# Four layers of attention and experts on eight cores: early layers filled with the third attention's key tiles, matmuls added in the gaps of TensorE, the tail of the keys reordered

## The chip, the cores and the metric

One Trainium2 chip, 8 of its cores. Each core runs the whole program for its own batch row (56 tokens, padded to 64 and held twice, as 128 rows); nothing is exchanged between cores. The metric is the device time in microseconds of the slowest core; the median over runs is compared.

## The reference

`x` is (8, 56, 256), the context `ctx` is (8, 1500, 256). Four layers follow one another, each an attention to the context and then a feed-forward with experts, both behind a layer norm and a gate:

```python
x = x + tanh(g_xattn[i]) * xattn_i(layernorm(x), ctx)     # i = 0..3
x = x + tanh(g_ffn[i])   * ffn_i(layernorm(x))
# xattn 0: softmax attention, 16 heads, clipped scores, mask, its own layer norm behind
# xattn 1: softmax attention, 4 key heads for 16 query heads, a slope times the distance
# xattn 2: linear attention: k = where(k > 0, k + 1, exp(k)); summary = k^T v over the 1500 keys; k_sum = sum of k
# xattn 3: every query sees the keys of all 8 batch rows (12000 keys); q, k, v and the softmax rounded to 8 bits
# ffn 0: 8 experts, best 2; ffn 1: 32 experts, best 8; ffn 2: 8 experts, best 2, and a shared one; ffn 3: 16, best 2, 2 shared
```

## The kernel before, in words

The program is written by hand, engine by engine: each stage is a class with a method for every engine (`tensor`, `scalar`, `vector`, `gpsimd`, `sync`), the methods are called in the order of the layers at the end of `build_program`, and each engine runs its list in that order. Nothing is planned: an instruction starts when the one before it on its engine is issued and its semaphores (`wait_ge`) have come. All DMAs are issued by SP, in one list.

The stages, with the names that the rest uses (the lines are those of the profile):

- **x0** (`Xattn0`, first attention). `Setup.sync` issues the whole context (`ctxT`, 1500 KB) first, then `x`, `ident`, the gates, `consts` and `pair_sum`; `early_loads` follows with `wk`, `bk` and the rest. TensorE makes the keys in 6 banks (L571), turns the norm, makes the queries (L623), then 12 tiles of 125 values (L576). The attention runs over 12 key tiles: `scores` (L585, a ring of two pairs of banks), a clip on VectorE (L685), an exponential on ScalarE (L657), `weigh` (L594). On TensorE `scores(n + 1)` stands ahead of `weigh(n)`. Behind it stand the denominator, the output projection (L614) and three projections of x1's keys (L777, and a float32 matmul with three partitions, L778); ScalarE's copies of those stand ahead of the next norm's root in its list.
- **f0, f1, f2, f3** (`Ffn`): 4, 16, 10 and 9 pairs of experts. Per pair: `up` (L323), the gate function on ScalarE (L381), a product on VectorE (L403), `turn` (L336), a copy on ScalarE (L387), `down` (L343). `LEAD` = 2: `turn(i)` stands behind `up(i + 2)`, `down(i)` behind `turn(i + 1)`. VectorE's chain of small routing steps (`route`) must be done before the first product. `Weights.sync` issues the pairs' weights into a ring of 9 slots (7 for f3); a slot is loaded again once its pair's `down` is done.
- **x1** (`Xattn1`): queries (L822), 24 matmuls whose maxima VectorE takes two banks at a time (L894), a shift (L835), then scores (L845), exponential (L880) and values (L852) over 12 tiles, output projection (L869).
- **x2** (`Xattn2`): for each of 12 tiles of keys a projection to k and v (L960, 8 records), on ScalarE a relu and an exponential, on VectorE a copy, a minimum and an addition, and `summarise` (L967), all of it behind x1 and f1 in every engine's list though it needs the context and `wkv` only. Then the output (L987, L992).
- **keys** (`Keys3`): the keys and values of all 96 tiles of the 8 rows, in 16 slabs of 6 tiles: projection (L1236), the scale of each head (L1365), whole steps as int16 (L1370) and as bfloat16 (L1371), back to float32 on GpSimd (L1346), turned by TensorE (L1246), and split into three bfloat16 parts (L1300, L1376, L1305, L1343) that SP stores to HBM (L1203). At the end VectorE makes the values' scale and two diagonal matrices (`vdiag`, L1399), TensorE spreads it (L1278) and `row_ready` is given.
- **x3** (`Xattn3`): 8 pairs of heads by 12 chunks of 1000 keys. A first pass takes maxima (`first`, L1518, and L1655 on VectorE), running `AHEAD` = 14 chunks ahead of the second pass (`second`, also L1518; exponential L1616 on ScalarE; transposes L1541; a copy L1667 or L1626; `weigh` L1552). The exponential of pair 0 waits for `bias_ready`, given when the maxima of its 12 chunks are there. The 14 maxima ahead begin after `row_ready`. The keys come back from HBM in slots of two chunks, three DMAs a slot (L1497).

`keep_busy(n, bank)` (L75) issues n matmuls of 512 columns whose result nobody reads; before, it is used in x3's end and at the start of f3 only.

## Time and profile before

| | us |
|---|---|
| median of 3 runs | 696.34 (695.78 to 714.79) |
| the profiled execution, its own time | 695.3 |
| its span on the slowest core (core 4) | 693.5 |
| spans of the eight cores | 683.1 to 693.5 |
| TensorE, VectorE, ScalarE, GpSimd busy | 597.8, 452.8, 389.8, 244.5 |

The span runs from the first to the last instruction of a core; 1.8 us of the execution lie around it. Busy times are of the slowest core. Every number below is of that core. The granted clock is the share of 2.4 GHz that TensorE was given in a stretch: 1.00 is 2.4 GHz, 0.50 is 1.2 GHz, anything between is a mean of the two.

### The profile page before, as it was taken

The page shows a single profiled execution, that of the slowest core. Times are in us where ns is not written, and L with a number is a line of the kernel's source. Part 1 is how long each engine was busy: PE and PEld are TensorE (multiplying, and loading weights), DVE is VectorE, ACT ScalarE, POOL GpSimd, SP SyncE. Part 2 cuts the span into 40 slices and gives each one's busy share as a digit, 9 for nine tenths or more (in the row PEclk, how much of TensorE's full clock was granted, in tenths as well). Part 3 has the DMA queues.
Part 4 walks back from the last instruction along what each step waited for, and adds up shares of the span by engine and source line. Part 5 has one row for each costly group of instructions (what it writes and reads, how often), then busy time and mean ns, then how long its engine had stood idle before and what let it go on. Part 6 is the DMA issues. An engine that isn't in the chain of part 4 may idle for free.

```text
span 693.5 us, 11536 instructions; the slowest of 8 cores (683.1 to 693.5 us)
## 1 busy us (share of the span) xinstructions
PE 597.8 (86%) x4213; PEld 314.7 (45%) x4213; DVE 452.8 (65%) x796; ACT 389.8 (56%) x649; POOL 244.5 (35%) x228
## 2 busy tenths in 40 slices
PE   1986868869797789899999999728999999998897
PEld 0555344335386444444444444322455555554443
DVE  1254546123255436898989899868799999997351
ACT  2225150553244355677777777530688888888921
POOL 2000000000000000454544545442688988889500
PEclk9999877778999699999999999955799999999999
DMA  8893022004960021253645445266233434438203
GB/s 221 254 235 78 0 74 64 1 1 122 242 158 0 16 106 50 84 179 131 199 135 176 158 153 180 104 141 200 73 109 110 114 112 113 113 110 268 79 1 95
DMA packets 52310, 82.52 MB, mean 119 GB/s; under 512 B 7368, under 2 KB 39084, under 8 KB 52254
## 3 DMA queue, kind: packets, MB, share of 16 engines
q1 hardware_dynamic: 52254, 81.78, 40.9%
q8 instruction: 34, 0.56, 0.4%
q14 instruction: 22, 0.18, 0.1%
HBM read 63.27 MB, written 18.49 MB: 118 GB/s over the span
## 4 chain that ended last, share of the span: by engine, by line
PE 59%; DVE 27%; ACT 5%; DMA 4%; issue 4%; SPq 1%; ACTq 0%; DVEq 0%
PE banks L1518 12%; PE banks L1236 9%; PE banks L1541 7%; DVE k_whole L1370 5%; DVE k_scale L1365 4%; PE banks L323 3%; PE banks L960 3%; DVE x_largest L1655 3%; PE banks L343 3%; PE banks L1552 3%; DMA w_down<-in_f_w_down 2%; DVE k_rest L1376 2%; PE banks L1246 2%; DVE x_largest L894 2%; PE banks L576 2%
## 5 line engine op out<-in xcount | busy, mean ns | idle before, releaser
L1236 PE MATMUL banks<-k_wkv,k_ctx 128*125 128x512 f32 x384 | 170.4, 593 | 1.3 <-ACT banks L1287 1.3
L1616 ACT ACTIVATE x_steps<-banks,x_bias,q_pair_scale 128x1000 uint16<-128x1000 f32 x96 | 113.7, 1185 | 45.3 <-PE banks L1518 42.6
L1655 DVE TENSOR_REDUCE x_largest<-banks 128x1 f32<-128x500 f32 x192 | 121.3, 671 | 9.1 <-PE banks L1518 9.0
L1346 POOL TENSOR_TENSOR k_k<-k_scale,k_whole 125x1536 f32<-125x1536 f32 x16 | 44.9, 2806 | 230.5 <-DVE k_whole L1371 230.5
L1518 PE MATMUL banks<-x_kS,q_qS 96*128 96x500 bf16 x384 | 122.7, 401 | 3.5 <-DVE x_largest L1655 1.6
L1236 PEld LDWEIGHTS banks<-k_wkv,k_ctx 128*125 128x125 f32 x384 | 69.5, 187 | 78.8 <-issue 78.3
L1641 POOL TENSOR_TENSOR x_v_steps<-values,k_row 125x256 f32<-125x256 f32 x96 | 68.6, 726 | 33.5 <-DVE values L1678 31.6
L1646 POOL TENSOR_SCALAR values<-x_v_steps 125x256 bf16<-125x256 f32 x72 | 77.0, 1070 | 6.3
L1343 POOL TENSOR_TENSOR k_part<-k_rest,k_part 128x750 bf16<-128x750 f32 x32 | 50.0, 1563 | 59.2 <-ACT k_part L1305 53.2
L1541 PE MATMUL banks<-ident,x_steps 128*128 128x128 bf16 x768 | 59.3, 220 | 7.0 <-ACT x_r8T L1626 2.4
L1541 PEld LDWEIGHTS banks<-ident,x_steps 128*128 128x128 bf16 x768 | 47.7, 98 | 21.4 <-issue 15.1
L1294 ACT ACTIVATE k_k<-banks 125x512 f32<-125x512 f32 x48 | 28.7, 598 | 50.5 <-PE banks L1236 50.5
L1287 ACT ACTIVATE banks<-k_bkv 125x1024 f32<-125x1024 f32 x48 | 49.4, 1031 | 3.5 <-PE banks L1225 2.9
L1518 PEld LDWEIGHTS banks<-x_kS,q_qS 96*128 96x128 bf16 x384 | 32.4, 99 | 37.8 <-DVE x_largest L1655 10.7
L1667 DVE CAST x_r8T<-banks 125x896 bf16<-125x896 uint16 x64 | 39.6, 618 | 14.7 <-PE banks L1541 14.4
L1357 DVE TENSOR_REDUCE k_row<-values 125x256 f32<-125x1536 f32 x16 | 45.6, 2850 | 0.0
L1246 PE MATMUL banks<-ident,k_k 125*128 125x125 f32 x192 | 28.2, 286 | 17.1 <-DVE k_rest L1376 17.1
L323 PE MATMUL banks<-w_in,xnT 128*64 128x192 f32 (+2 forms) x288 | 37.4, 400 | 4.5 <-DMA w_down<-in_f_w_down 4.4
L1365 DVE TENSOR_REDUCE k_scale<-k_k 125x96 f32<-125x1536 f32 x16 | 28.1, 1753 | 17.9 <-ACT values L1295 17.7
L1246 PEld LDWEIGHTS banks<-ident,k_k 125*128 125x128 f32 x192 | 22.7, 148 | 37.5 <-issue 37.2
L403 DVE SCALAR_TENSOR_TENSOR h<-banks,w_pair,act_g 128x96 f32<-128x96 f32 (+2 forms) x39 | 12.2, 322 | 41.9 <-ACT act_g L381 41.8
L387 ACT ACTIVATE hT<-banks 96x128 f32<-96x128 f32 (+2 forms) x39 | 10.7, 274 | 48.8 <-PE banks L336 48.8
(277 smaller groups left out, 837.1 us busy)
## 6 DMA issues: line engine op xcount, KB each, us to landing
k_parts<-k_part SPq DMA_DIRECT2D x48, 375.0 KB, 3.2
x_kS<-k_parts SPq DMA_DIRECT2D x144, 125.0 KB, 2.6
k_ctx<-in_all_ctxT SPq DMA_DIRECT2D x16, 750.0 KB, 5.1
w_in<-in_f_w_in SPq DMA_DIRECT2D x20, 384.0 KB
w_down<-in_f_w_down SPq DMA_DIRECT2D x20, 192.0 KB
w_in<-in_f_w_in SPq DMA_DIRECT2D x10, 352.0 KB
w_in<-in_f_w_in SPq DMA_DIRECT2D x6, 512.0 KB
w_down<-in_f_w_down SPq DMA_DIRECT2D x10, 176.0 KB
```

The source lines that it names most:

```text
L323: last = nc.tensor.matmul(self.up_ps[i % self.UP_RING][t * TP:(t + 1) * TP], P.xnT[:, c, t * TP:(t + 1) * TP], w_in[:, t, c, 0:2 * F], sta ...
L1236: last = nc.tensor.matmul(self.kv_ps[t // 2 % self.PAIR_RING][:, t % 2, :], self.ctx[s % self.CTX_RING][:, c, j * KP:(j + 1) * KP], self.w ...
L1246: last = nc.tensor.transpose(self.turn_ps[:, j // 3, (j % 3) * KP:(j % 3 + 1) * KP], self.k[s % self.K_RING][:, j, h * 128:(h + 1) * 128], ...
L1287: nc.scalar.activation(self.kv_ps[q % self.PAIR_RING], self.bkv[0:KP].unsqueeze(1).broadcast_to([KP, 2, 2 * D]), ACT.Copy).then_inc(self.s ...
L1343: nc.gpsimd.tensor_tensor(self.part[2][:, h], self.rest[h][:], self.part[1][:, h], ALU.subtract).then_inc(self.part2_done, 1)
L1365: link(nc.vector.tensor_reduce(self.scale[r][:], self.heads(self.k[s % self.K_RING][:]), X_AXIS, ALU.max, apply_absolute_value=True))
L1518: return nc.tensor.matmul(bank, self.queries.qS[:, g // self.NC, :], slot[:, at:at + KC], start=True, stop=True)
L1541: last = nc.tensor.transpose(self.turn_ps[:, i, :], bits[:, i * KP:i * KP + 128], P.ident16[:])
L1616: nc.scalar.activation(self.steps[g % 2][:, 0:self.CHUNK].rearrange("p (k n) -> p k n", k=2), self.score_ps[g % 2], ACT.Exp, bias=self.bia ...
L1641: nc.gpsimd.tensor_tensor(self.v_steps[g % 2][:], self.keys.v32[:, c * self.TILES:(c + 1) * self.TILES, p * 2 * HD:(p + 1) * 2 * HD], self ...
L1646: nc.gpsimd.tensor_scalar(self.v8[:, c * self.TILES:(c + 1) * self.TILES, p, :], self.v_steps[g % 2][:], ROUND, -ROUND, ALU.add, ALU.add)\
L1655: nc.vector.tensor_reduce(self.largest[:, p % 2, 2 * c + k:2 * c + k + 1], self.first_bank(g, k), X_AXIS, ALU.max).then_inc(self.max_done, 1)
```

## The change

- **Start.** `first_loads` issues `wk`, the first 500 columns of the context and `bk` ahead of everything; the other 1000 columns follow the constants (`second_loads`). The keys' banks are made third by third. `pair_sum` joins the loads awaited before the queries.
- **x0.** A third pair of score banks; `scores(n + 2)` ahead of `weigh(n)`. The weights of f1 are issued only when x0's last `weigh` is done. x1's three-partition matmul takes bfloat16 operands of four partitions.
- **x2's tiles** 0 to 7 of 12 are projected, taken and (0 to 3) exponentiated earlier, through one bank: tile 0 in f0, 1 to 3 in x1, 4 to 7 in f1, where six half projections stand at pairs 9 to 14. `summarise` accumulates onto a bank that ScalarE has cleared. ScalarE takes k and v (three activations a tile), and the two additions per tile (`fk`, `fsum`) go to GpSimd. Only tiles 8 to 11 are projected in x2.
- **Fillers.** `keep_busy` stands around norms, routing, shifts and output projections of x0, x1, x2 and the feed-forwards; other banks are used so that they are free.
- **Ffn.** `LEAD` goes from 2 to 3.
- **Keys' tail.** The last slab's order on each engine is changed: maxima of chunks 0 and 1 stand between the last slab's steps, its bfloat16 cast and `vdiag` go to ScalarE, the slots 0 to 4 and the second pair's first are loaded between the last stores, and the last slab's first part has a buffer of its own.
- **x3.** Chunks 0 to 2 are scored within the keys; the 14 maxima ahead are taken in the order 0 to 9, 12, 13, 10, 11; fillers stand between; `second(0)` follows them all. The parts lie in HBM so that a slot is one DMA of 96 rows instead of three of 32.

```diff
+    def clear_sums(self, columns):
+
+        n = columns // 128
+        self.nc.scalar.activation(self.ps[:, 7, 0:columns].rearrange("p (n c) -> p n c", n=n), self.ident[:].unsqueeze(1).broadcast_to([128, n, 128]), ACT.Copy, scale=0.0)
...
-        sp.dma_start(P.ctxT[:], P.dram["own_ctxT"].rearrange("(c p) t -> p c t", p=128)).then_inc(P.ctx_loaded, 16)
...
+        if ffn.k == 1:
+            sp.wait_ge(self.x0.pv_done, KN)
...
-    UP_BANKS, LEAD = (0, 1, 7, 5), 2
+    UP_BANKS, LEAD = (0, 1, 4, 5), 3
+    BRIDGES, ROUTE_BRIDGE = ((0, 2, 0), (2, 2, 3), (10, 2, 3), (12, 3, 3)), 4
     UP_RING = len(UP_BANKS)
+    LATE_WEIGHTS = 9
...
+        if x2:
+            for w in range(2):
+                x2.project(pe, x2.EARLY_EXP * k, w)
+        if k == 1:
+            x2.summarise(pe, x2.EARLY_EXP - 2)
...
+            if k == 1 and self.LATE_WEIGHTS <= i < self.n // 2:
+                at = i - self.LATE_WEIGHTS
+                if at < 2 * (x2.EARLY - x2.EARLY_EXP - 1):
+                    x2.project(pe, x2.EARLY_EXP + 1 + at // 2, at % 2)
+                else:
+                    x2.summarise(pe, x2.EARLY_EXP - 1)
             if i < self.n // 2:
                 up(i)
+            if i == self.LEAD and not self.biased:
+                P.keep_busy(self.ROUTE_BRIDGE, 3)
...
+        P.keep_busy(2, 3)
         pe.wait_ge(P.acc_ready, k + 1)
...
+            if k == 1 and i in (1, 2):
+                (x2.take_k, x2.take_v)[i - 1](act, x2.EARLY_EXP)
+            at = i - self.LATE_WEIGHTS
+            if k == 1 and at in (0, 2, 4):
+                x2.take_k(act, x2.EARLY_EXP + 1 + at // 2)
+                x2.take_v(act, x2.EARLY_EXP + 1 + at // 2)
...
+        if k == 0:
+            x2.take_k(act, 0)
+            x2.take_v(act, 0)
+            act.wait_ge(P.acc_ready, 1)
+            P.clear_sums(256)
...
+        self.score_ps = [P.ps[:, b:b + 2, :] for b in (3, 5, 1)]
...
+    def first_loads(self, sp):
+
+        P, dram = self.P, self.P.dram
+        sp.dma_start(self.wk[:], dram["x0_wk"].rearrange("(c p) n -> p c n", p=128)).then_inc(self.wk_loaded, 16)
+        ctxT = dram["own_ctxT"].rearrange("(c p) t -> p c t", p=128)
+        sp.dma_start(P.ctxT[:, :, 0:KC], ctxT[:, :, 0:KC]).then_inc(self.wk_loaded, 16)
+        sp.dma_start(self.bk[:], dram["x0_bk"]).then_inc(self.wk_loaded, 16)
+
+    def second_loads(self, sp):
+
+        P, ctxT = self.P, self.P.dram["own_ctxT"].rearrange("(c p) t -> p c t", p=128)
+        sp.dma_start(P.ctxT[:, :, KC:], ctxT[:, :, KC:]).then_inc(P.ctx_loaded, 16)
+        sp.dma_start(P.pair_sum[:], P.dram["pair_sum"]).then_inc(self.loaded, 16)
...
-                h, c3 = u // 3, u % 3
+                h, c3 = u % 2, u // 2
+                if u == 2:
+                    pe.wait_ge(P.ctx_loaded, 16)
...
-            wait(pe, self.clip_done, n - 1)
+            wait(pe, self.clip_done, n - 2)
...
+        scores(1)
         for n in range(KN):
-            if n + 1 < KN:
-                scores(n + 1)
+            if n + 2 < KN:
+                scores(n + 2)
             weigh(n)
+        P.keep_busy(3, 1)
...
+        P.keep_busy(1, 7)
         next_layer.project(pe, 1)
...
-        nc.tensor.matmul(P.ps[:, 1 + c3, 0:KC], self.k_pick[:], self.k_rows[:, keys], start=False, stop=True).then_inc(self.proj_done, 1)
+        nc.tensor.matmul(P.ps[:, 1 + c3, 0:KC], self.k_pick[:].bitcast(BF16), self.k_rows[:, keys].bitcast(BF16), start=False, stop=True).then_inc(self.proj_done, 1)
...
-        slot, k = u // 2 % 4, u % 2
+        slot, k = u // 2 % 3, u % 2
...
@@ Xattn1.tensor
+        for w in range(2):
+            x2.project(pe, 1, w)
         self.norm.tensor(pe)
...
+        P.keep_busy(2, 0)
         pe.wait_ge(self.q_taken, 1)
...
+        pe.wait_ge(self.max_done, self.THIRDS * self.G - 3)
+        for w in range(2):
+            x2.project(pe, 2, w)
+        for n in range(2):
+            x2.summarise(pe, n)
+        pe.wait_ge(self.max_done, self.THIRDS * self.G - 2)
+        P.keep_busy(2, 0)
...
         pe.wait_ge(self.pick_ready, 1)
...
@@ Xattn1.scalar
+        x2.exponential(act, 0)
+        for n in (1, 2):
+            x2.take_k(act, n)
+            x2.exponential(act, n)
+            x2.take_v(act, n)
...
+        act.wait_ge(self.num_done, 1)
+        P.clear_sums(256)
+        x2.take_k(act, 3)
+        x2.exponential(act, 3)
+        x2.take_v(act, 3)
...
@@ Xattn2
+    EARLY, EARLY_EXP, RING = 8, 4, 8
...
+    def project(self, pe, n, w):
+
+        P, nc = self.P, self.P.nc
+        if n == 0:
+            pe.wait_ge(self.loaded, 16 * self.N_LOADS)
+        if n < self.EARLY:
+            wait(pe, self.v_taken, n)
+            wait(pe, self.k_taken, n)
+        else:
+            pe.wait_ge((self.k_taken, self.v_taken)[w], n - 1)
+        for c in range(KT):
+            last = nc.tensor.matmul(self.kv_bank(n, w), P.ctxT[:, c, n * KP:(n + 1) * KP], self.wkv[:, c, w * D:(w + 1) * D],
+                                    start=(c == 0), stop=(c == KT - 1), skip_group_check=True)
+        last.then_inc(self.k_done if w == 0 else self.v_done, 1)
...
+        for n in range(self.EARLY + 1, KN):
+            for w in range(2):
+                self.project(pe, n, w)
+            for m in (2 * n - 14, 2 * n - 13):
+                self.summarise(pe, m)
+        self.summarise(pe, KN - 2)
+        P.keep_busy(4, 0)
...
+    def take_k(self, act, n):
...
+        nc.scalar.activation(self.pos[:, r], self.kv_bank(n, 0), ACT.Relu)
+        nc.scalar.activation(self.fk[:, r], self.kv_bank(n, 0), ACT.Relu, scale=-1.0).then_inc(self.k_taken, 1)
...
+        self.exponential(act, self.EARLY_EXP, self.EARLY - self.EARLY_EXP)
+        for n in range(self.EARLY, KN):
+            self.take_k(act, n)
+            self.exponential(act, n)
+            self.take_v(act, n)
...
+        nc.gpsimd.memset(self.fsum[:], 0.0).then_inc(self.fsum_done, 1)
+        for n in range(KN):
+            r = n % self.RING
+            pool.wait_ge(self.exp_done, self.exps(n))
+            nc.gpsimd.tensor_tensor(self.fk[:, r], self.fk[:, r], self.pos[:, r], ALU.add).then_inc(self.fk_done, 1)
+            if n < KN - 1:
+                pool.wait_ge(self.fk_done, n + 1)
+                pool.wait_ge(self.fsum_done, n + 1)
+                nc.gpsimd.tensor_tensor(self.fsum[:], self.fsum[:], self.fk[:, r], ALU.add).then_inc(self.fsum_done, 1)
...
@@ Keys3.sync
+        s = self.SLABS - 1
+        x3.sync_first(sp, range(x3.IN_CTX))
+        store(s - 1, (0, 1))
+        x3.sync_first(sp, range(x3.IN_CTX, x3.FIRST_SLOTS))
+        store(s - 1, (2,))
+        store(s, (0,))
+        sp.wait_ge(self.turn_done, 2 * self.SLABS)
+        x3.load(sp, x3.NEXT_SLOT)
+        store(s, (1, 2))
...
@@ Keys3.tensor
+        turn(s - 1, 0)
+        pe.wait_ge(self.kv_taken, self.PAIRS)
+        P.keep_busy(9, 5)
+        turn(s - 1, 1)
+        pe.wait_ge(self.queries.qS_ready, 1)
+        for g in range(2):
+            for k in range(2):
+                x3.first(pe, g, k)
+        turn(s, 0)
+        P.keep_busy(2, 5)
...
+            x3.first(pe, 2, k)
+        P.keep_busy(2, 5)
+        turn(s, 1)
...
@@ Keys3.scalar
+        first_part(s - 1, 0)
+        second_part(s - 1, 0)
+        first_part(s - 1, 1)
+        act.wait_ge(self.last_steps, 1)
+        nc.scalar.activation(self.steps[s % 2], self.whole[s % 2][:], ACT.Copy).then_inc(self.last_steps, 1)
+        second_part(s - 1, 1)
+        first_part(s, 0)
+        act.wait_ge(self.diag_done, 1)
+        for h in range(2):
+            last = nc.scalar.activation(self.vdiag[:, h, :], P.ident[:], ACT.Copy, scale=self.vinv[:, h:h + 1])
+        last.then_inc(self.diag_done, 1)
+        first_part(s, 1)
+        second_part(s, 0)
+        act.wait_ge(self.row_done, 1)
+        nc.scalar.activation(self.row[:], self.vscale_ps[0:KP, 256:256 + D], ACT.Copy).then_inc(self.row_ready, 1)
+        second_part(s, 1)
...
@@ Keys3.vector
+        scales(s)
+        rest(s - 1, 0)
+        steps(s)
+        rest(s - 1, 1)
+        largest(s)
...
+        x3.maxima(dve, 0)
...
-            last = nc.vector.tensor_scalar(self.vdiag[:, h, :], P.ident[:], self.vinv[:, h:h + 1], None, ALU.mult)
-        last.then_inc(self.diag_done, 1)
-        dve.wait_ge(self.row_done, 1)
-        nc.vector.tensor_copy(self.row[:], self.vscale_ps[0:KP, 256:256 + D]).then_inc(self.row_ready, 1)
+        nc.vector.reciprocal(self.vinv[:], self.v_scale[:]).then_inc(self.diag_done, 1)
+        rest(s, 0)
+        x3.maxima(dve, 1)
+        rest(s, 1)
...
@@ Xattn3
+    FIRST_ORDER = list(range(NC - 2)) + [NC, NC + 1, NC - 2, NC - 1]
+    NEXT_SLOT = NC // SLOT
+    FIRST_SLOTS, IN_CTX, EARLY = 5, 3, 3
...
-            sp.dma_start(self.kS[r][x * 2 * HD:(x + 1) * 2 * HD, :],
-                         self.keys.kT_dram[x, p * 2 * HD:(p + 1) * 2 * HD, c * self.CHUNK:(c + self.SLOT) * self.CHUNK]).then_inc(self.k_loaded[r], 16)
-
-    def sync_first(self, sp):
+        sp.dma_start(self.kS[r], self.keys.kT_dram[p * 2 * HD:(p + 1) * 2 * HD, :, c * self.CHUNK:(c + self.SLOT) * self.CHUNK].rearrange("d x t -> (d x) t")).then_inc(self.k_loaded[r], 16)
...
+        for g in self.FIRST_ORDER[self.EARLY:]:
...
             for k in range(2):
+                P.keep_busy(2 - k, 5)
                 first(g, k)
-            if g >= self.AHEAD - 2:
-                second(g - self.AHEAD + 2)
+        P.keep_busy(4, 5)
+        for g in range(2):
+            second(g)
```

## Rows read from the trace of the kernel before

**Rows 1.** The chain of waits by engine, the page's part 4

```profile
PE 59%; DVE 27%; ACT 5%; DMA 4%; issue 4%; SPq 1%; ACTq 0%; DVEq 0%
```

**Rows 2.** Stretches: us; PE, PEld, DVE, ACT, POOL busy (count); PEclk; DMA share; GB/s

```profile
14.00:42.00 28.00, 26.53 (x86) 15.62 (x88) 8.20 (x32) 5.92 (x11) 1.08 (x2) 1.00 0.90 247
...
89.00:103.50 14.50, 11.05 (x60) 6.27 (x60) 6.35 (x28) 6.99 (x18) 0.00 (x0) 0.74 0.31 79
103.50:155.40 51.90, 40.95 (x281) 19.09 (x281) 18.89 (x26) 19.06 (x30) 0.00 (x0) 0.73 0.10 25
...
229.50:250.50 21.00, 19.72 (x137) 12.09 (x138) 6.61 (x29) 5.85 (x23) 0.00 (x0) 0.77 0.31 101
...
446.00:493.00 47.00, 27.30 (x83) 10.94 (x84) 36.13 (x57) 12.37 (x18) 18.96 (x16) 0.55 0.54 148
```

**Rows 3.** The start, order of time: start, us, what, [idle before and its releaser]

```profile
14.04 11.87 PE L571 MATMUL banks<-ctxT,x_wk 128*128 128x500 f32 x24 [14.04 <-DMA x_bk<-in_x_bk]
```

**Rows 4.** DMA issues of the first 16 us (KB each, us from issue to landing)

```profile
ctxT<-in_own_ctxT SPq DMA_DIRECT2D x1, 1500.0 KB, 9.3
...
x_bk<-in_x_bk SPq DMA_DIRECT2D x1, 1.0 KB, 8.4
```

**Rows 5.** A step of x0's loop, chain of waits (start, us, what)

```profile
45.67 0.98 PE banks L585 x8
...
46.67 1.10 DVE x_clipped L685
...
47.80 1.14 ACT x_probs L657
```

**Rows 6.** Output projections of x1 and of x3, chain of waits

```profile
148.25 3.71 PE banks L869 x16
...
663.89 1.04 PE banks L1604 x8
```

**Rows 7.** ScalarE in x1's attention, in order of time

```profile
126.67 2.66 ACT L880 ACTIVATE x_probs<-banks,x_ebias,x_escale 125x448 f32<-125x448 f32 x4 [23.18 <-PE banks L845]
...
132.51 11.86 ACT L880 ACTIVATE x_probs<-banks,x_ebias,x_escale 125x448 f32<-125x448 f32 x18 [0.62 <-PE banks L845]
```

**Rows 8.** TensorE in f1, behind a load

```profile
183.86 0.87 PE L323 MATMUL banks<-w_in,xnT 128*64 128x192 f32 x8 [0.72 <-DMA w_down<-in_f_w_down]
```

**Rows 9.** x2's loop and its end, in order of time

```profile
211.06 1.89 PE L960 MATMUL banks<-x_wkv,ctxT 128*125 128x256 f32 x8
...
213.23 1.89 PE L960 MATMUL banks<-x_wkv,ctxT 128*125 128x256 f32 x8
...
218.64 1.34 PE L967 MATMUL banks<-x_vx,x_fk 125*128 125x129 f32 x8 [0.89 <-DVE x_fk L1030]
```

**Rows 10.** GpSimd's and VectorE's costliest groups, the page's part 5

```profile
L1655 DVE TENSOR_REDUCE x_largest<-banks 128x1 f32<-128x500 f32 x192 | 121.3, 671 | 9.1 <-PE banks L1518 9.0
...
L1641 POOL TENSOR_TENSOR x_v_steps<-values,k_row 125x256 f32<-125x256 f32 x96 | 68.6, 726 | 33.5 <-DVE values L1678 31.6
```

**Rows 11.** The keys' tail and x3's start, chain of waits

```profile
455.67 4.21 DMA k_parts<-k_part
...
465.92 3.04 DVE k_vdiag L1399 x2
...
471.62 11.80 DVE x_largest L1655 x20
```

**Rows 12.** ScalarE's exponentials at x3's start

```profile
487.13 1.18 ACT L1616 ACTIVATE x_steps<-banks,x_bias,q_pair_scale 128x1000 uint16<-128x1000 f32 x1 [21.12 <-PE banks L1518]
...
496.30 1.19 ACT L1616 ACTIVATE x_steps<-banks,x_bias,q_pair_scale 128x1000 uint16<-128x1000 f32 x1 [0.63 <-PE banks L1518]
```

**Rows 13.** DMA issues, the page's part 6

```profile
k_parts<-k_part SPq DMA_DIRECT2D x48, 375.0 KB, 3.2
x_kS<-k_parts SPq DMA_DIRECT2D x144, 125.0 KB, 2.6
```

**Rows 14.** TensorE in f3, behind the last load

```profile
684.44 1.08 PE L323 MATMUL banks<-w_in,xnT 128*64 128x256 f32 x8 [0.77 <-DMA w_down<-in_f_w_down]
```

More of the change, by code:

```diff
@@ L964, in summarise @@
[L964 to L970 removed]
+        for w in range(2):
+            self.project(pe, self.EARLY, w)
         self.norm.tensor(pe)
@@ L1741, in build_program @@
             x1.allocate_values()
[L1742 to L1744 removed]
+            x0.next_values_taken, x1.den_pick, weights.x0 = x1.v_taken, x0.den_pick, x0
+            x0.allocate()
+            x1.allocate(x2)
+            x2.allocate()
         with ExitStack() as P.region:
```

403 lines of the change are left out of this document (202 added, 201 removed).

## The prediction

> **What bounds the kernel now.** I read the share of each engine in the chain of waits first, then cut the span into its stages, and then read each stage in order of time. The chain lies on TensorE for 59% and on VectorE for 27% [rows 1]: no single engine carries the kernel, each stage has its own bound. The reader is to see in the stretches that the early layers are chains, not work [rows 2]: from 103.5 to 155.4 TensorE's granted clock is 0.73, a mean of 2.4 and 1.2 GHz, in f2 0.77, and in the keys' tail with x3's start (446 to 493) it is 0.55 with TensorE busy 27 of 47 us. At the very start TensorE waits 14.04 us for a load [rows 3]. The long stages, the keys (250 to 446) and x3's steady part (493 to 658), are 361 us and the change touches neither loop but for its loads. So all of its effect lies in some 330 us.
>
> **The sum, part by part**, against the profiled execution's 695.3 us (span 693.5 and 1.8 around it).
>
> *Start, -6.5.* `bk` is issued at 5.57 and lands 8.4 us later behind 1500 KB of context, which takes 9.3 us itself [rows 3, 4]. At the 247 GB/s at which the loads run once they flow [rows 2], 1500 KB are 6.1 us, so 3.2 us are latency. After: 769 KB ahead, 3.1 us, plus 3.2, plus the issue at 0.74: TensorE starts at about 7.1 instead of 14.04. The rest of the context (1996 KB in all) is there at 0.74 + 3.2 + 8.1 = 12.0, the third bank needs it at about 12. The loads awaited before the queries (3735 KB) land at about 19, TensorE wants them at 19. Two near ties, so I take 6.5 of 6.9; ends -3 and -7.5.
>
> *x0's loop, -5.5.* A tile takes 1.95 us on average, because scores (0.98), clip (1.10), exponential (1.14) and `weigh` (0.60) of tile n + 2 follow `weigh(n)`: 3.92 us for two tiles [rows 5]. With three score banks the same chain serves three tiles (1.3 us each), and the bound becomes TensorE, 0.98 + 0.60 = 1.6. Twelve tiles at 1.6 in place of 28 us with the lead-in of 3.4: 22.5, so -5.5. A stall of 2.4 us near 57 us, which the chain puts down to issue, is in the 28 and not in the 22.5; if it stays the term is -3.5, which is one end, the other is -7 (1.45 us a tile). f1's first weights (five pairs, 2.9 MB, 12 us at 247 GB/s) are now issued behind x0's last `weigh`, near 57 us, and are there near 70, long before f1; SP has only f1's later pairs behind them, which wait for f0 anyway.
>
> *x0's end and f0, -2.1.* Three float32 matmuls of three partitions become bfloat16 (1.10 us to about 0.3, x0's end in order of time). ScalarE's copy of the third projection ended at 87.28 and the norm's root, ready at 84.56, stood behind it: 1.1 us sooner, with a clearing activation of 0.5 already counted against it. In f0 (clock 0.74 [rows 2]) four `up` at full clock take 0.87 each in place of 1.37, less a filler of 0.85 us: -1.0. Ends 0 and -4.
>
> *x1, -6.5.* The output projection takes 3.71 us for 16 records, 0.23 each; in x3's end, behind fillers, the same shape takes 1.04 for 8, 0.13 each [rows 6]. At full clock it saves 1.8, the query matmuls (16 records, 3.68) 1.6, the first scores 1.1, the shift 0.5. The first six exponentials take from 126.67 to 132.51, the next 18 take 0.66 each [rows 7]: at full clock 1.9. Sum 6.9; against it some 0.4 for fillers in front of work that is ready. x2's tiles 1 to 3 (1.73 us of TensorE each) lie where TensorE waits for VectorE: behind the update of x, beside the last three maxima (3.3 us), beside the reciprocal. ScalarE is idle for 23 us there [rows 7], its twelve activations hide. Ends 0 (cold clock, below) and -8.
>
> *f1, +0.8.* From pair 10 on the pairs come at the pace of their loads, 2.4 us, TensorE waits 0.72 a pair [rows 8]. A half projection is 0.87, six of them stand there: +0.15 each, 0.9. `LEAD` 3 adds one `turn` and `down` behind the last `up`, +0.75; the last pairs' waits and a faster router give back 0.8. The first `down` comes no later, since the first product (VectorE's routing chain) is later than four `up`s. If the cover is gone it is 5.2 us. Ends 0 and +4.
>
> *x2, -14.5.* The loop is 2.17 us a tile, 12 tiles, ends at 219.98 [rows 9]. After, tiles 8 to 11 remain for TensorE: about 10.5 us from 194.3, to 203.3 with the pending `summarise`. Late next is GpSimd: its additions of tiles 4 to 7 wait for one exponential that ends at 193.3. An addition of 125x256 from SBUF has its nearest row at 726 ns [rows 10]; 15 of them are 10.9 us, 204.2, and 0.4 of waits; then `summarise(11)` and the four small sums, 1.1: 205.7, so -14.2. The output projection at full clock gives -0.9, fillers and the extra relu cost 0.6. Ends -10 (additions at 1.07 us, GpSimd's other row) and -16.
>
> *f2, -2.7.* 21 us at a clock of 0.77 [rows 2]. The first product is ready at 234.9 by VectorE's chain, cold or not; after it the cold `turn`, `up` and `down` of two pairs go, 1.6 us, and with four `up`s done the tail is 1.1 shorter. Ends 0 and -3.5.
>
> *Keys' tail and x3's start, -8.2.* Before, the chain is: parts' store 4.21, two diagonal matrices 3.04, then 24 maxima of 0.59 to 0.67 of which 20 are one piece of 11.80 [rows 10, 11], and the first exponential at 487.13 [rows 12]. The store goes (own buffer), `vdiag` goes to ScalarE, and VectorE becomes the bound from end to end: its own instructions from 446.7 to the last of four early maxima and the last split are 15.6 us and 1.5 of waits, 463.8; 24 more maxima are 14.2 to 16.1, extras 1.5: first exponential at about 481, -6.1. The next four exponentials took 9.17 us at half clock [rows 2, 12]; VectorE's pace (two maxima, two thirds of a copy) is 1.8: 7.1, so -2.1. SP: one 375 KB store takes 3.2 us, a 125 KB load 2.6 [rows 13]; slots 0 to 4 and the second pair's first are issued ahead of stores that nobody awaits before slot 5; slot 5 waits for the last store, lands at about 474 and is wanted at 476. The dearer end: VectorE waits there. Ends -2 (slot or clock late) and -12.
>
> *f3, +1.7.* Its eighth and ninth pairs are loaded once the first `down` is done, and TensorE waits 0.77 us for the last [rows 14]. Here `up` is 1.24 us and routing is short, so a fourth `up` ahead of the first `turn` makes that `down`, and the load, 0.9 later, and one more `turn` and `down` stands behind the last `up`: 0.8. Ends 0 and +3.
>
> Sum: -6.5 - 5.5 - 2.1 - 6.5 + 0.8 - 14.5 - 2.7 - 8.2 + 1.7 = -43.5: 651.8. The execution stands 1.0 below the median shown, so **652.8**.
>
> **A rule against it.** Two tensor_scalar of 128x128 on VectorE took 3.04 us [rows 11] beside two GpSimd subtractions of 1.5 us each; the same shape takes 0.28 in x2. The Trainium skill (SBUF — State Buffer, "SBUF: two separate sides") says that VectorE and GpSimd hold a shared port pair as a lock for a whole instruction, the other blocking. By this rule, which the trace bears out, the additions moved to GpSimd hold up VectorE's short steps: the lock rival below.
>
> **The rivals.**
> (a) *The clock isn't held.* For: in x1 TensorE is busy 41 of 52 us and still has 0.73 [rows 2]. Against: behind fillers the records are 0.13 us [rows 6]. Without it x1's 6.5, f0's 1.0, f2's 2.7, x2's 0.9 and 2.0 in x3 are lost: 652.8 + 13.1 = 665.9.
> (b) *The tail gives nothing:* slot 5 or the cast on ScalarE comes late and the wait is moved only. For: ties of 2 us. 652.8 + 8.2 = 661.0.
> (c) *The lock:* GpSimd's additions fall beside f1's routing and x2's products, four steps held up by 0.73 us: 652.8 + 3 = 655.8.
> (d) *Slower: one DMA a slot starves x3.* In the steady part a slot serves two chunks, 3.6 us. If a load of 96 rows moved through fewer engines and one slot followed another every 5.0 us, 43 slots would cost 43 x 1.4 = 60: 713. It turns slower than before at 43.5 / 43 = 1.0 us over the pace, 4.6 us a slot. Against: a 375 KB store as one DMA takes 3.2 us [rows 13], and nine slots overlap.
> (e) *The filling does nothing,* x2's early tiles cost in x1 and f1 what they save: 652.8 + 14 = 666.8. For: f1 has 0.72 us a pair only [rows 8]. Against: x1's idle places.
>
> **The numbers.** Forecast 0.52 (its own range 645 to 660), (a) 0.15, (b) 0.12, (c) 0.12, (d) 0.02, (e) 0.07. The range reaches from 643 to 669, which takes in (a), (b), (c), (e) and the ends of the large terms together; below it lies 0.1, above it 0.1 (pairs of rivals, and (d)). A difference of 2% is 13.9 us and about what a measurement can tell from none. Faster by over 2% is under 682.4, which only (d) or three rivals together miss: 0.96; within 2% 0.02; slower 0.02.
>
> **What would show it.** Right: TensorE's first matmul near 7 us; x0's tiles at 1.6; clock near 1.00 in x1 and f2; x2 from the update of x to the next in 23 us instead of 37, with GpSimd the releaser of its last `summarise`; first exponential of x3 35 us after the last projection of the keys instead of 41; f3 1 to 2 us longer. Wrong: a start released by the second context load, `k_taken` or `v_taken` as a releaser in f1, a slot's load as releaser of `first`, or an x3 pace above 1.8 us.

## The result, and the profile after

The changed kernel takes 0.9492 of the time before (95% interval 0.9461 to 0.9524): against the 696.34 us above that is 661.0 us, 35 us less, where 652.8 were forecast. In eight of its ten executions, and in some of the kernel before, some cores ran at a lower clock, in the profiled one in the keys' stage (medians over all executions: 679.31 us, before 698.01), so the ratio and the stages below leave those out, and runs e5 to e8, on a chip where every execution was so (before too, 713.79), are compared stage by stage. In a later set of runs on another chip the same kernel came to 0.9484 (0.9449 to 0.9519, run e9).

Stages, medians over the cores, from one update of `x` to the next (eight cores before, six after):

| stage | before | after | change | forecast |
|---|---|---|---|---|
| first matmul | 12.75 | 7.09 | -5.7 | start: -6.5 |
| to the first scores | 27.90 | 28.86 | +1.0 | (in it) |
| x0, from its scores | 39.69 | 33.67 | -6.0 | x0 and f0: -7.6 |
| f0 | 16.80 | 13.43 | -3.4 | (in it) |
| x1 | 51.79 | 44.85 | -6.9 | -6.5 |
| f1 | 36.89 | 40.49 | +3.6 | +0.8 |
| x2 | 37.20 | 22.35 | -14.9 | -14.5 |
| f2 | 22.73 | 21.55 | -1.2 | -2.7 |
| keys, to the last projection | 194.56 | 194.57 | 0.0 | 0 |
| tail, to the first exponential | 40.59 | 37.63 | -3.0 | -6.1 |
| x3, to its end | 178.62 | 176.04 | -2.6 | -2.1 |
| f3 | 24.63 | 26.34 | +1.7 | +1.7 |

The changes add up to some -37; the slowest core gained 35. The forecasts start from the rows of core 4, the slowest before, and on that core some stages were longer than in the median: its first matmul went from 14.04 to 7.38, x0 from 42.06 to 33.99, f2 from 24.46 to 22.65, the tail from 41.55 to 39.78.

The start of the changed kernel on core 4, the core of [rows 3], as waits of TensorE (what waited, for what; us in total, times, longest):

```profile
PE banks L616 <- DMA x_bk<-in_x_bk: 7.4, 1, 7.4
```

and one line of the view of the keys' matmuls by what their engine waited for there:

```profile
  DMA ctxT<-in_own_ctxT: 0.8, 1
```

The first bank starts at 7.38 instead of 14.04, as worked out. The second context load was called a near tie, and is late by 0.8 us: most of the +1.0 behind it.

x0's loop, chain of waits on core 0 (start, us, what):

```profile
47.94 0.53 PE banks L639 x32
48.48 0.95 PE banks L630 x8
49.43 0.53 PE banks L639 x32
```

Where [rows 5] go from TensorE to VectorE to ScalarE and back, TensorE now follows itself: 1.48 us a tile, 0.1 less than the 1.6 worked out.

x1 to f2 and the tail on core 0, windows as in [rows 2] (us; busy PE, PEld, DVE, ACT, POOL; granted clock; DMA share; GB/s). The lines are x0's loop with its end, x1, f1, x2, f2 and the tail:

```profile
39.44:73.96 34.52, 29.04 (x514) 18.77 (x515) 22.74 (x33) 16.32 (x18) 0.00 (x0) 0.90 0.53 126
87.62:132.46 44.84, 42.15 (x325) 20.92 (x324) 18.89 (x27) 23.89 (x46) 5.75 (x8) 1.00 0.15 42
132.46:172.95 40.49, 38.28 (x269) 22.12 (x268) 10.66 (x42) 14.89 (x53) 0.00 (x0) 1.00 0.71 170
172.95:195.30 22.35, 21.04 (x128) 15.41 (x127) 5.62 (x20) 11.73 (x28) 10.72 (x15) 1.00 0.40 98
195.30:216.87 21.57, 20.40 (x159) 11.38 (x156) 8.72 (x37) 7.57 (x27) 0.00 (x0) 1.00 0.28 97
411.45:446.53 35.08, 24.79 (x112) 11.12 (x112) 31.28 (x51) 10.49 (x16) 18.30 (x16) 0.90 0.73 187
```

On this core the clock is 2.4 GHz through x1 and f2, where [rows 2] had 0.73 and 0.77. That is not so everywhere: in x1 five of the eight cores have 1.00 and take 44.8 us, three have 0.89 and take 46.7 to 47.0. In run e9, the same kernel, seven of eight have 0.89, and x1 takes 46.7 in the median, 5.1 us less than before and not 6.9. Its core 2:

```profile
80.10:126.82 46.72, 44.03 (x325) 22.79 (x324) 18.98 (x27) 23.92 (x46) 5.78 (x8) 0.89 0.16 38
```

x1's output projection, in order of time on core 0, takes 1.95 us against 3.71 [rows 6]:

```profile
129.99 1.95 PE L934 MATMUL banks<-x_wo,x_oT 128*64 128x256 f32 x16 [0.35 <-DVE x_oT L979]
```

f1, TensorE in order of time on core 0:

```profile
151.86 0.87 PE L335 MATMUL banks<-w_in,xnT 128*64 128x192 f32 x8
152.67 0.31 PE L348 MATMUL banks<-ident,h 128*96 128x128 f32 x1
152.91 0.65 PE L355 MATMUL banks<-w_down,hT 96*64 96x256 f32 x4
154.40 1.13 PE L1043 MATMUL banks<-x_wkv,ctxT 128*125 128x256 f32 x4 [0.83 <-ACT x_feature_v L1106]
155.45 0.87 PE L335 MATMUL banks<-w_in,xnT 128*64 128x192 f32 x8
```

(L1043 x4 is a half projection, L335 `up`, L348 `turn`, L355 `down`.) A pair without a half projection takes 1.48 us, with one 2.69, and ahead of the third and the fifth of the six TensorE waits another 0.8 for ScalarE, which copies the tile's values (`take_v`, its signal `v_taken`). The wait for a load, 0.72 us in [rows 8], is gone in all of f1.

x2's end, chain of waits on core 0:

```profile
184.37 0.70 POOL x_feature L1142
185.07 0.07 issue
185.14 0.72 POOL x_feature_sum L1146
185.86 0.69 POOL x_feature L1142
186.55 0.04 issue
186.59 0.71 PE banks L1052 x4
```

and the last `summarise`, in order of time:

```profile
188.08 0.52 PEld L1052 LDWEIGHTS banks<-x_feature_v,x_feature 125*128 125x128 f32 x4 [0.40 <-POOL x_feature L1142]
```

GpSimd releases the last `summarise` and the one before it, as forecast. The tail, waits on core 0, tail of 35.1 us:

```profile
POOL k_part L1497 <- DMA k_parts<-k_part: 7.6, 1, 7.6
...
PE banks L1683 <- DMA x_kS<-k_parts: 6.1, 2, 4.7
```

its DMA issues from 412 to 434 us (KB each, median us from issue to landing):

```profile
k_parts<-k_part SPq DMA_DIRECT2D x6, 375.0 KB, 6.1
x_kS<-k_parts SPq DMA_DIRECT2D x6, 375.0 KB, 7.9
```

and on core 1, tail of 39.9 us:

```profile
POOL k_part L1497 <- DMA k_parts<-k_part: 9.4, 1, 9.4
PE banks L1683 <- DMA x_kS<-k_parts: 8.1, 2, 5.0
```

TensorE's `first` waits for slots' loads (slot 0's and slot 5's), GpSimd for a store: the sign that the prediction gave for this step going wrong. f3, waits of TensorE on core 0:

```profile
PE banks L335 <- DMA w_down<-in_f_w_down: 1.7, 2, 1.2
```

### The profile page after: what moved, and what is told of

Its sections match the earlier page's. It is cut to its first block, busy times and chain, and to the rows that moved or that the text cites. A ratio compares the mean times of both kernels' runs of the same rounds, so it can differ in the third digit from the quotient of the medians.

```text
span 678.1 us, 11703 instructions; the slowest of 8 cores (648.2 to 678.1 us)
## 1 busy us (share of the span) xinstructions
PE 625.6 (92%) x4343; PEld 325.8 (48%) x4343; DVE 435.1 (64%) x754; ACT 395.8 (58%) x677; POOL 261.1 (38%) x252
## 4 chain that ended last, share of the span: by engine, by line
PE 64%; issue 17%; DVE 7%; DMA 5%; POOL 3%; ACT 3%; SPq 1%; ACTq 0%; POOLq 0%; DVEq 0%
PE banks L1361 26%; PE banks L1683 12%; PE banks L1715 7%; PE banks L1371 3%; PE banks L1726 3%; DMA k_parts<-k_part 2%; PE banks L621 2%; PE banks L335 2%; PE banks L75 2%; PE banks L630 1%; PE banks L355 1%; DMA ctxT<-in_own_ctxT 1%; POOL x_feature L1142 1%; POOL x_feature_sum L1146 1%; PE banks L616 1%
## 5 line engine op out<-in xcount | busy, mean ns | idle before, releaser
L1361 PE MATMUL banks<-k_wkv,k_ctx 128*125 128x512 f32 x384 | 196.6, 668 | 1.3 <-ACT banks L1424 1.3
L1792 ACT ACTIVATE x_steps<-banks,x_bias,q_pair_scale 128x1000 uint16<-128x1000 f32 x96 | 113.6, 1183 | 39.6 <-PE banks L1683 37.0
L1683 PE MATMUL banks<-x_kS,q_qS 96*128 96x500 bf16 x384 | 116.9, 383 | 10.5 <-DMA x_kS<-k_parts 8.5
L1361 PEld LDWEIGHTS banks<-k_wkv,k_ctx 128*125 128x125 f32 x384 | 78.0, 210 | 93.1 <-issue 92.6
L1715 PEld LDWEIGHTS banks<-ident,x_steps 128*128 128x128 bf16 x768 | 46.8, 97 | 22.0 <-issue 13.0
L1522 DVE TENSOR_REDUCE k_scale<-k_k 125x96 f32<-125x1536 f32 x16 | 28.0, 1753 | 39.5 <-ACT values L1432 39.4
L1683 PEld LDWEIGHTS banks<-x_kS,q_qS 96*128 96x128 bf16 x384 | 32.1, 98 | 39.9 <-issue 11.1
L1844 DVE CAST x_r8T<-banks 125x896 bf16<-125x896 uint16 x64 | 39.6, 619 | 15.0 <-PE banks L1715 14.8
L75 PE MATMUL banks<-ident 128*128 128x512 bf16 x164 | 47.4, 395 | 0.0
L1142 POOL TENSOR_TENSOR x_feature<-x_feature,x_feature_pos 125x256 f32<-125x256 f32 x12 | 8.8, 734 | 96.6 <-ACT x_feature L1112 96.6
L435 DVE SCALAR_TENSOR_TENSOR h<-banks,w_pair,act_g 128x96 f32<-128x96 f32 (+2 forms) x39 | 12.2, 322 | 45.8 <-ACT act_g L402 45.7
L1371 PEld LDWEIGHTS banks<-ident,k_k 125*128 125x128 f32 x192 | 25.6, 156 | 27.4 <-issue 25.5
```

The lines of the kernel that those rows point to most:

```text
L75: self.nc.tensor.matmul(self.ps[:, bank, :], self.ident16[:], self.ident16[:].unsqueeze(1).broadcast_to([128, 4, 128]), start=True, stop=True)
L1361: last = nc.tensor.matmul(self.kv_ps[t // 2 % self.PAIR_RING][:, t % 2, :], self.ctx[s % self.CTX_RING][:, c, j * KP:(j + 1) * KP], self.w ...
L1371: last = nc.tensor.transpose(self.turn_ps[:, j // 3, (j % 3) * KP:(j % 3 + 1) * KP], self.k[s % self.K_RING][:, j, h * 128:(h + 1) * 128], ...
L1683: return self.P.nc.tensor.matmul(bank, self.queries.qS[:, g // self.NC, :], slot[:, at:at + KC], start=True, stop=True)
L1715: last = nc.tensor.transpose(self.turn_ps[:, i, :], bits[:, i * KP:i * KP + 128], P.ident16[:])
L1792: nc.scalar.activation(self.steps[g % 2][:, 0:self.CHUNK].rearrange("p (k n) -> p k n", k=2), self.score_ps[g % 2], ACT.Exp, bias=self.bia ...
```

## The experiments

**e1, no fillers.** Every added `keep_busy` goes.

```diff
-    BRIDGES, ROUTE_BRIDGE = ((0, 2, 0), (2, 2, 3), (10, 2, 3), (12, 3, 3)), 4
+    BRIDGES, ROUTE_BRIDGE = ((0, 0, 0), (0, 0, 3), (0, 0, 3), (12, 3, 3)), 4
...
-        P.keep_busy(2, 0)
```

> Leaves out every filler matmul that the change added (those that the kernel before had stay); the numbers are for undisturbed cores against the changed kernel's stages (x1 44.9 us, f0 13.4, f2 21.6, x2 22.4, last projection of the keys to the first exponential 37.8). Theory: the fillers hold TensorE's clock where the early tiles leave gaps. Then the granted clock falls under 0.85 in x1 and f2, x1 takes 50 to 51 us, f0 14.4, f2 23 to 24, x2 23, and the whole is 10 to 13 us longer (ratio to before 0.964 to 0.968). Rival: the early tiles of the next layer alone fill the gaps. Then all stages stay within 1 us and the ratio stays at 0.949.

Ratio 0.9518 (0.9407 to 0.9628). Medians: x1 45.7 (44.4 to 47.0), f0 13.6, f1 40.4, x2 24.2, f2 22.2, x3 177.6. The windows of x1, x2 and f2 on core 0:

```profile
83.45:130.41 46.96, 43.55 (x318) 22.74 (x318) 18.89 (x27) 23.14 (x44) 5.41 (x8) 0.93 0.12 32
170.85:194.51 23.66, 18.65 (x104) 15.13 (x102) 5.62 (x19) 11.85 (x28) 10.73 (x15) 0.81 0.32 89
194.51:216.64 22.13, 19.33 (x142) 12.13 (x142) 8.71 (x38) 7.78 (x27) 0.00 (x0) 0.82 0.28 95
```

Neither theory: against the changed kernel's medians the fillers are worth 1.9 us in x2, 1.6 in x3 and 0.6 in f2. In x1 nothing is shown: 45.7 is 0.8 more than in the first runs, but e3, e4 and e9, with all fillers, have 46.7 to 46.8, so x1 keeps most of its clock without them. f2 runs at 0.82 here and is only 0.6 longer; on three other cores it has 0.69 and takes 27 us. In the tail the granted clock is 0.54 to 0.62 on all cores, against 0.83 to 0.90 with fillers, and the median of 37.1 is no longer: the tail does not hang on TensorE's clock.

**e2, LEAD 2** in all expert layers: `UP_BANKS, LEAD = (0, 1, 4, 5), 2`.

> LEAD back from 3 to 2 in all four expert layers, the fourth up bank stays. Theory: f1 is 3.6 us longer because the six half projections (1.1 us each) are more than the 3.3 us of load waits that stood there, and because with LEAD 3 ScalarE's takes run one pair late, so that TensorE waits twice 0.8 us for v_taken. Then f1 goes from 40.5 to 38 to 39 us with no wait for v_taken in it, f3 from 26.3 to 24.6 (one load chain and one turn and down less behind the last up), and f0 and f2 get 0.7 longer each (one up more behind the first product). In sum -2.5. Rival: f1's 3.6 us are the tiles' work alone and LEAD plays no part there: f1 stays above 39.7. Second rival: f3's 1.7 us come from somewhere else than LEAD: f3 stays at 26.3.

Ratio 0.9469 (0.9395 to 0.9542), the same as the changed kernel within the error. f0 13.6, f1 39.4 on all cores, f2 22.1, f3 25.3. In f3 TensorE has one wait on core 0, and it is not for a load:

```profile
PE banks L348 <- DVE h L435: 0.4, 1, 0.4
```

f1's two waits for `v_taken` went too, but it waits 0.7 us longer for its first product (1.3 instead of 0.6): -1.1, not -2. LEAD costs f3 1.0 of its 1.7 us in the median; the best core has 24.7, as before the change.

**e3, takes one pair earlier** in f1's ScalarE list:

```diff
-            if k == 1 and at in (0, 2, 4):
+            if k == 1 and at in (-1, 1, 3):
```

> In f1 ScalarE takes the three late tiles one pair earlier in its own order (at pairs 8, 10 and 12 instead of 9, 11 and 13), LEAD stays 3. Theory: TensorE's two waits of 0.8 us for v_taken come from ScalarE's order alone: they vanish, and f1 goes from 40.5 to 38.9 us; the pairs with a half projection keep the pace of 2.69 us. Rival: ScalarE then blocks on v_done ahead of the hT copy that TensorE wants next, and the wait only moves to down: f1 stays at 40.5 or grows.

f1 38.76 to 38.78 on all eight cores, no wait for `v_taken`: the theory. The one execution took 654.73 us.

**e4, two score banks in x0** (the ring that `scores` and the clip go round has two again).

```diff
-            wait(pe, self.clip_done, n - 2)
+            wait(pe, self.clip_done, n - 1)
...
-            if n + 2 < KN:
-                scores(n + 2)
+            if n + 1 < KN:
+                scores(n + 1)
```

> x0's score banks back from three to two (scores of tile n+1 ahead of weigh(n)), all else of the change stays. Theory: the third bank made the whole of x0's gain: a tile goes from 1.48 back to about 1.95 us, x0 (scores to update of x) from 33.9 to 39.5 us, TensorE waits for the exponential in each tile. Rival: a part of the gain came from taking f1's weight loads out of the loop (they now wait for x0's last weigh): then x0 gets only some 3 us longer, to 37.

x0 38.9 us, +5.2 (37.5 to 39.2); ratio 0.9525 (0.9454 to 0.9596). Two tiles in the chain of waits on core 0:

```profile
46.95 0.60 PE banks L639 x32
47.55 0.98 PE banks L630 x8
48.53 0.02 issue
48.55 1.10 DVE x_clipped L734
49.66 0.02 issue
49.68 1.14 ACT x_probs L705
50.82 0.04 issue
50.87 0.60 PE banks L639 x32
```

3.92 us for two tiles, the step of before: the third bank made 5.2 of x0's 6.0.

**e5, thin tiles.** e1's kernel, with tiles 1 to 7 projected in 8 columns; it leaves out the other 248 of their 256 columns, and its output is not the reference's:

```diff
+            columns = 8 if 0 < n < self.EARLY else D
```

> The kernel without the added fillers, and the seven early tiles 1 to 7 of the x2 layer are projected with 8 columns in place of 256, so that they cost TensorE next to nothing in x1 and f1; all waits, takes and summaries stay. (It leaves out most of the keys and values of these tiles.) Theory: with the fillers gone x1 still took 45.7 us because the tiles themselves hold the clock. Then without both the granted clock of x1 falls to 0.75 to 0.85 and x1 takes 49 to 52 us although it has 5 us less to do; f1 loses the six half projections (6.4 us) and both waits, gets its load waits back, and takes 36 to 37 us. Rival: something else holds the clock in x1 (the bfloat16 matmuls at x0's end, the new order): then x1 has the tiles' 5 us less on TensorE, of which some lies on its path, and takes 42 to 45 us.

x1 takes 54.0 us (52.4 to 55.6), more than the theory's 49 to 52 and more than the 51.8 before the change; f1 38.1 on three cores, 42.8 to 49.3 on five. x1 and f1 on core 0:

```profile
83.49:139.07 55.58, 51.97 (x316) 27.73 (x317) 19.02 (x27) 23.86 (x45) 5.74 (x8) 0.59 0.10 26
139.07:177.21 38.14, 35.66 (x258) 22.55 (x259) 10.66 (x42) 15.03 (x52) 0.00 (x0) 0.90 0.71 176
```

and f1 on core 6:

```profile
137.47:186.77 49.30, 47.29 (x256) 27.87 (x257) 10.67 (x42) 15.02 (x52) 0.00 (x0) 0.64 0.63 159
```

On core 0 the clock in x1 falls to 0.59, with 5 us less to do. Where no fillers stand, the tiles hold it, in x1 and in f1, so moving x2's work forward pays twice. Whether the fillers alone would hold it was not run. How much f1 would take without the tiles at full clock stays open: the thin tiles' takes still cost the two waits of 0.8, and core 0's clock was 0.90.

**e6 to e8, the tail.** e6: the turn of the last slab and of `vmax` ahead of `first`. e7: a buffer of its own for the third part of the last slab.

```diff
-        for g in range(2):
-            for k in range(2):
-                x3.first(pe, g, k)
         turn(s, 0)
...
+        for g in range(3):
+            for k in range(2):
+                x3.first(pe, g, k)
```

> In the keys' tail TensorE turns the last slab's first half and the values' maxima ahead of x3's first two chunks, and VectorE takes the first chunk's maxima behind the values' scale, so that the wait for slot 0's load (2 to 5 us) holds up neither. Theory: the tail ends with the store of the third part and slot 5's load, and GpSimd has waited 7 us for an earlier store by then: taking the wait for slot 0 away only makes the wait for slot 5 longer, the median over the cores from last projection to first exponential stays at 37 to 38 us (within 1). Rival: the wait for slot 0 is on the path: it falls by 1.2 to 2.4 us on every core, to 35 to 36.

```diff
-            nc.gpsimd.tensor_tensor(self.part[2][:, h],
+            nc.gpsimd.tensor_tensor(self.parts(2, s)[:, h],
...
-                wait(pool, self.stored[2], 16 * s)
+                if s < self.SLABS - 1:
+                    wait(pool, self.stored[2], 16 * s)
```

> The third part of the last slab gets a buffer of its own, so that GpSimd doesn't wait for the store of the slab before (6.5 to 9.4 us of wait in all runs so far); nothing else is changed. Theory: the last store is issued 2 to 2.5 us sooner, slot 5 lands that much sooner, and the tail loses the wait for it: last projection to first exponential from 37.6 to about 36 (a median over the cores; 2 us and more on the cores whose tail takes 40 to 43, where this wait is longest). Rival: the stores themselves are slow, as the memory moves only 90 to 170 GB/s in the worst stretches, and the second part's store (ScalarE waits 5 us for its buffer on the slow cores) ends as late: no change within 0.7 us.

e8 has the two edits above, e3's, and:

```diff
+        self.LEAD = 2 if biased else 3
...
-        self.exponential(act, self.EARLY_EXP, self.EARLY - self.EARLY_EXP)
+        for n in range(self.EARLY_EXP, self.EARLY, 2):
+            self.exponential(act, n, 2)
```

> Five small edits of the changed kernel at once: the tail's order and the buffer of its own for the third part (as in the two runs before this one), the late tiles taken one pair earlier in f1, LEAD 2 in the last expert layer alone, and the exponential of tiles 4 to 7 in two instructions of two tiles, so that GpSimd starts 0.5 us sooner in x2. Theory: f1 38.8 us in place of 40.5, f3 25 in place of 26.3, x2 21.9 in place of 22.35 (GpSimd is the late one there), the tail 35 in place of 37.6. Sum -6.1: some 655 us, ratio to before 0.940. Rival for x2: TensorE and ScalarE are as late as GpSimd, x2 stays at 22.35. Rival for the tail: only the slot's wait moves, 37.

Medians of the tail: e6 36.5 us (35.1 to 38.2), e7 36.3 (34.1 to 40.5), e8 38.8 (35.5 to 41.2). The cores of one kernel differ by more than its edit was to bring, and e8 has both edits and the longest tail: nothing follows on e6 and e7. In e8 f1 is 38.8, f3 25.1, x2 21.8 on its two best cores (22.4 before the edit), as the theory had it; 671.16 us against 713.79 before.

The waits say what differs. In e8 GpSimd no longer waits for a store, but on core 4 (tail 39.9) it waits here:

```profile
POOL k_k L1507 <- ACT k_whole L1468: 8.6, 1, 8.6
...
ACT k_part L1444 <- DMA k_parts<-k_part: 6.2, 1, 6.2
```

The copy of the last steps, which the change gave to ScalarE, stands behind a second part that waits for its buffer's store. GpSimd's last product, both turns, the value scale and the maxima hang on it. On the changed kernel's cores it starts 7.0 us behind the last projection (five of eight) or 9.3 to 10.5.

**e9 to e12, on one chip.** e9 is the changed kernel unedited. e10's edit:

```diff
         first_part(s - 1, 0)
-        second_part(s - 1, 0)
         first_part(s - 1, 1)
         act.wait_ge(self.last_steps, 1)
         nc.scalar.activation(self.steps[s % 2], self.whole[s % 2][:], ACT.Copy).then_inc(self.last_steps, 1)
+        second_part(s - 1, 0)
         second_part(s - 1, 1)
```

> The changed kernel itself, unedited, on the same chip as the three edited ones of this call. Both theories: ratio to before 0.945 to 0.955; tail (last projection of the keys to the first exponential, median of the eight cores) 37.5 to 39 us, with the copy of the last slab's steps on ScalarE starting 7.0 us after the last projection on some cores and 8 to 10.5 us on the others.

> The changed kernel with one edit: in the tail ScalarE copies the last slab's steps ahead of the second part of the slab before. That part waits for the store of the slab two before, and in the changed kernel the copy stands behind it; GpSimd's product of the last slab, both its turns, the value scale and the last maxima hang on the copy. Theory: on the cores where the store is late (4 to 6 us of ScalarE's wait) the copy now starts at 7.0 us behind the last projection as on the others, and their tail falls by 2 to 3 us; the median tail is 1 to 1.5 us below the unedited kernel's of the same call. Rival: the late stores end the tail by themselves, through slot 5 (it is loaded behind the last store); the copy starts at 7.0 us everywhere and the tail stays within 0.5 us.

e11 is e8 with e10's edit and a buffer of its own for the last slab's second part as well. These buffers take the place of whole steps that are no longer needed, and GpSimd's first step in x3 waits for two more signals.

```diff
-            wait(act, self.stored[1], 16 * s)
-            nc.scalar.activation(self.part[1][:, h],
+            if s < self.SLABS - 1:
+                wait(act, self.stored[1], 16 * s)
+            nc.scalar.activation(self.parts(1, s)[:, h],
```

> The combined kernel (tail's order, late tiles taken one pair earlier, LEAD 2 in the last layer, the split exponential) with the copy first and with buffers of their own for the second and the third part of the last slab, so that neither ScalarE nor GpSimd waits for a store between the last projection and the last maxima. Theory: x2 21.8, f1 38.8, f3 25.0, and the tail 35 to 35.5 us; ratio to before 0.937 to 0.941, 0.008 to 0.012 below the unedited kernel. Rival: the tail is held by how fast stores and slot loads move (110 to 140 GB/s where two neighbouring cores are in it at once): tail 37 or more and a gain of 3.5 us from f1, f3 and x2 alone.

e12 is e11 with another order on SP:

```diff
-        x3.sync_first(sp, range(x3.IN_CTX))
-        store(s - 1, (0, 1))
-        x3.sync_first(sp, range(x3.IN_CTX, x3.FIRST_SLOTS))
-        store(s - 1, (2,))
+        x3.sync_first(sp, range(2))
+        store(s - 1)
+        x3.sync_first(sp, range(2, x3.FIRST_SLOTS))
```

> As the run before, and in the tail only slots 0 and 1 are loaded ahead of the three stores of the slab before, slots 2 to 4 behind them. Theory: the first stores then share the transfers with 750 KB of slots less, the third part's store lands 2 us sooner, and slots 2 to 4 are still in time: the tail is 0.5 to 1.5 us shorter than in the run before. Rival: slots 2 to 4 land too late for the maxima, which then wait: the tail is 1 to 3 us longer.

| | us | ratio (interval) | tail, median (range) |
|---|---|---|---|
| e9 | 657.75 | 0.9484 (0.9449 to 0.9519) | 36.5 (33.8 to 39.9) |
| e10 | 658.08 | 0.9469 (0.9430 to 0.9507) | 35.2 (33.8 to 38.3) |
| e11 | 652.33 | 0.9398 (0.9363 to 0.9433) | 36.5 (35.2 to 37.4) |
| e12 | 652.73 | 0.9394 (0.9357 to 0.9430) | 36.5 (35.4 to 39.4) |

e10: the copy starts at 7.0 us on all eight cores (e9: 7.0 to 9.0), and the median falls by 1.2. But in e9 two pairs of neighbouring cores ended their last projection within 1 us of each other and in e10 none did (the last section shows why that matters); against e9's other four cores (33.8 to 35.7) there is no gain. The copy's lateness is shown, its price is not.

e11 beats the changed kernel, 5.4 us under e9 with intervals apart. x2 is 21.8 (-0.6), f1 38.8 (-1.7), f3 24.9 (-1.6), in all 3.9; the other 1.5 go with a narrower tail, whose worst is 37.4 instead of 39.9, though the median is unchanged, and no run separates them. Neither theory was right in the tail: ahead of the last maxima the waits for stores are gone, and a wait of my own order has come. VectorE in e11, core 4:

```profile
424.17 0.94 DVE L1542 TENSOR_TENSOR k_rest<-banks,k_k 128x750 f32<-128x750 f32 x1 [2.45 <-ACT k_k L1439]
```

The last turn stands behind chunks that wait for maxima (1.4 us). Where the loads are quick the changed kernel's order is the shorter, 33.8 at best; e11's buffers in that order were not tried. e12: no difference.

## Why the prediction was right or wrong

*Start.* Right in its main number (7.38 on core 4, 7.09 in the median, 7.1 worked out); the near tie of the second context load fell the wrong way, 0.8 us. On core 0 the loads ahead of the queries were late besides: the last is issued only at 13.76, behind a row of issues of 0.5 to 1.3 us each, and TensorE gets on at 22.1 instead of 19. -4.7 in place of -6.5, inside its ends.

*x0 and f0.* -9.4 in place of -7.6. The loop's mechanism is right: e4 gives back 5.2 of the 5.5. Its size is in part luck: the 28 us come from core 4, whose x0 took 42.06 against 39.69 in the median and held a stall of 2.4, and a tile takes 1.48, not 1.6. Mis-sized was f0: all four `up`s stand ahead of the first product, where TensorE waits anyway, so the cold fourth `up` of 1.3 us left the path, and the filler that I charged with 0.85 lies in that wait and costs nothing: the first `turn` comes 8.5 us behind the update of `x` on core 0, before 10.5 on core 4.

*x1.* -6.9 against -6.5, but -5.1 in e9, where seven cores have 0.89 instead of 1.00. Most of rival (a) didn't happen, and not because of the fillers: in e1, without them, x1 stays within the spread of the unedited kernel; in e5, without the tiles as well, it is 54.0 us. The prediction put the clock down to fillers and called the tiles hidden work.

*f1.* The step that failed: "six of them stand there: +0.15 each". I set one wait of 0.72 against each half projection of 0.87. All load waits on TensorE in f1 before come to 3.3 us in four pieces on core 0, and on core 4 to 3.6 in five, at pairs 11 to 15, while the halves stand at pairs 9 to 14; the six halves cost 1.2 each, 7.3, a `summarise` 0.65, and two waits of 0.8 come with them. LEAD 3 makes the latter: it moves TensorE's turns one pair on, and ScalarE's list, with the takes at fixed places, moves along. `v_taken` as a releaser in f1 was named as a sign of this; e3 takes it away, -1.7.

*x2.* Right in size (-14.9 against -14.5) and in who is late: e8 and e11 start GpSimd earlier by splitting one exponential, and x2 takes 0.56 less.

*f2.* -1.2 in place of -2.7. The step that failed was to take core 4's f2 for all: before, five cores had a clock of 0.85 and took 22.7 to 22.8 us, three had 0.74 or 0.75 and took 24.5. With LEAD 2 at full clock (e2) f2 takes 22.1, so the low clock cost 0.5 on the five and 2.3 on the three, core 4 among them; the third `up` ahead is worth 0.6. Core 4's f2, as a window:

```profile
226.60:251.06 24.46, 20.93 (x142) 12.66 (x142) 8.73 (x37) 7.78 (x27) 0.00 (x0) 0.75 0.26 87
```

On core 3 of the changed kernel the clock fell all the same, to 0.82, and f2 took 27.9.

*The tail.* -3.0 in place of -6.1. The step that failed is the line on SP: 3.2 us for a store and 2.6 for a load came from medians over the whole kernel [rows 13]. On core 0 six slots and six stores of 375 KB are issued within 22 us of the tail; a slot lands in 7.9 us in the median (4.5 to 9.7), a store in 6.1, and a store holds GpSimd for 6.2 to 9.4 on seven of the eight cores. So rival (b) is right for 3.1 of its 8.2 us; the 2.1 in x3 came. VectorE, "the bound from end to end", is busy 31.28 of 35.08 us on core 0.

*x3 and f3.* -2.6 and +1.7, as forecast. LEAD 3 is f3's cause for 1.0 us of the 1.7 in e2 and for 1.3 to 1.5 in e8 and e11, through the load wait (1.7 to 0 on core 0). e1 gives back 1.6 of x3's 2.6, as rival (a) had priced it (2.0).

*The rivals.* (c): in f1 GpSimd does nothing (0.00 us busy on core 0); in x2 its additions keep 0.72 to 0.86 us, and VectorE's steps of x2's end come behind them: no cost is seen. (d) is out: x3 is shorter with one load a slot. (e) is out by the table: x1, f1 and x2 together take 18.2 us less. The whole, -35, falls 1 us outside the forecast's own range (645 to 660) and inside the wide one; f1, the tail, the start and f2 miss by 2.8, 3.1, 1.8 and 1.5, and x0 with f0 gives 1.8 more than forecast. That 661.0 is also rival (b)'s time is chance: most of the miss lies outside the tail.

## What to carry to other kernels

Before you hide work in an engine's waits, add up the waits of that stage, and put the sum, not the mean of one, against the work. When a pipeline's lead changes, every engine's hand-written list shifts against the others: look for the instructions with fixed places. Take a transfer's duration from the stretch where it will run, with its neighbours in the queue; a median over the kernel is of its quiet parts.
